# Two orderings changed in a six-stage metaformer kernel: the gate shares of the mixture layer, and TensorE's order in the focal output stage

## The chip, the cores and the metric

One core of a Trainium2 chip runs the whole program. It has five engines that work side by side, each on its own instruction list in order: TensorE (PE in the profile, with its weight loads as PEld), VectorE (DVE), ScalarE (ACT), GpSimd (POOL) and SyncE (SP), which here only issues DMAs. They wait for one another by semaphores. The metric is the device time of one execution in microseconds, and for a kernel the median of its runs.

## The reference

Two transformer-like layers over an activation of 32 images of 56x56 pixels and 128 channels, all in fp32. The second and the fifth stage are the ones that the change touches. In outline:

```
x = x + window_attention(ln(x))                       # stage 1, att
t = t + moe(ln(t))                                    # stage 2, moe: 8 experts, best 2
    probs = softmax(x @ router_w + router_b); top_p, top_i = top_k(probs, 2)
    top_p = top_p / sum(top_p)
    out = sum over the 2 chosen of top_p * (x @ expert_w[e] + expert_b[e])
x = x + focal(ln(x))                                  # stages 3 to 5: foc, conv, mod
    q, ctx, gates = split(x @ Wf + bf)
    ctx_all = sum of gelu(depthwise convolutions of ctx) * gates
    modulator = ctx_all @ Wh + bh
    y = layernorm(q * modulator) * gamma + beta
    out = y @ Wp + bp
t = t + recurrent(ln(t))                              # stage 6, rec, 3136 steps
```

With two chosen experts the normalised shares are sigmoid(l1 - l2) and sigmoid(l2 - l1) of their logits, which is how the kernel makes them.

## The kernel before, in words

The stages run one after the other, and each writes its result to DRAM. Within a stage every engine has a function of its own that walks the steps n = 0, 1, 2, ... and in each step does pieces of work that belong to different tiles (n + 1, n + 10, n - 3, ...): a pipeline written out by hand. The order of the calls within `step` is the order on the engine. `run_steps` unrolls a few steps ahead, then runs a loop whose body holds U steps, and then unrolls the rest. `hold(engine, sem, value, ticks)` waits until a semaphore has reached a value.

**Stage 2 (moe), 112 steps of 7 tiles.** For each tile t, TensorE multiplies by experts 4 to 7 (half 1) and then by experts 0 to 3 (half 0), into one of two PSUM buffers. ScalarE scales the first four results by their gates (`pick`, L730, result `scaled`). GpSimd adds these up in pairs (`pair` L675, `join` L682), and VectorE mixes the other four and adds GpSimd's sum (`mix`, L842, and `add_others`, L880). Between these, VectorE does the routing of the next step in 15 small operations (`route`, L794): operation 7 makes `gap`, the difference of the two best logits, at the end of the mix of tile 2; ScalarE's `shares` (L725) turns it into two sigmoids; operation 12, in the mix of tile 3, reads them. ScalarE's order in a step is pick 0, `front`, pick 1, 2, 3, `shares`, pick 4, `norm`, pick 5, 6.

**Stage 5 (mod), 224 steps: 32 images of 7 parts.** A part passes through these pieces, in this order:
- `turn_context` (PE, L1904): transposes the context of part n + 11 into PSUM `pt`, a single buffer. ScalarE copies it out to `cT` (`context_out`).
- `modulator` (PE, L1914): multiplies `cT` of part n + 10 by Wh into `pm`, which has two buffers. It waits until `gate` of the part two earlier (n + 8) has read its buffer: `hold(pe, gated, n.val(1, -1))`.
- `gate` (VectorE, L1793, three operations): multiplies q by the modulator, part n + 9 in step n. ScalarE squares the result (`square`, part n + 8).
- `project` (PE, L1923): part n + 1, the projection and the sum of squares into `pz` (two buffers). For the first part of an image it waits for all seven gates and squares of that image. It waits also for the residual of the part two earlier.
- VectorE's row of small operations on `pz`: `y_mean` (L1812, the one that waits for `project`), `y_mean_square`, `y_variance`; then GpSimd takes the power -1/2 (`roots`, L1714), and VectorE does the `residual` (L1826).
- VectorE's statistics of the sum, ScalarE's `norm_z` (part n - 2), and TensorE's `gram_of` (L1936, part n - 3), which waits for `norm_z`.

VectorE's order in step n is residual(n), y_mean(n+1), negate(n-2), y_mean_square(n+1), x_variance(n-1), y_variance(n+1), x_parts(n), gate(n+9), x_statistics(n). ScalarE's is context_out(n+11), square(n+8), norm_z(n-2). TensorE's is project(n+1), modulator(n+10), gram_of(n-3), turn_context(n+11). The loop body here is 14 steps (two images); 14 steps stand before the loop, 13 turns of it follow, and 28 steps after it. From step 214 on there is no modulator left to do.

Of the kernel before, what the change touches and what calls it, by code (L numbers as in the profile page):

```python
# [85 lines left out]
def hold(eng, sem, value, ticks):  # L86


    eng.wait_ge(sem, value)
    eng.sem_inc(ticks, 1)  # L90
# [456 lines left out]
def expert_stage(nc, B, x1, router_w, router_b, expert_w, expert_b, erank, ident, x2):  # L547
# [18 lines left out]
    with S.ctx:  # L566
# [141 lines left out]
        def _(act):  # L708
            def front(n, first):
                if first >= 1:  # L710
                    act.wait_ge(expert_done[0], n.val(T, -T))
                    act.sem_inc(ticks, 1)
                for b, (t0, t1) in enumerate(HALVES):
                    act.wait_ge(turned[b], n.val(1, 1))
                    act.activation(xnT[:, n.slot(2), t0:t1, :], px[:, b, 0:(t1 - t0) * P], ACT.Copy).then_inc(xT_out[b], 1)

            def norm(n):
                a = n.slot(2)
                hold(act, nmean_done, n.val(1, 1), ticks)
                for t in range(TP, T):  # L720
                    ins = act.activation(xn[:, a, t, 0:C - 1], xin[:, n.slot(4), t, 0:C - 1], ACT.Identity,
                                         bias=nmean[:, a, t:t + 1], scale=rstd[:, a, t:t + 1])
                ins.then_inc(normed_act, 1)

            def shares(n):  # L725
                act.wait_ge(routing, n.val(ROUTE_OPS, GAP_READY))
                act.activation(share[:, 0, :], gap[:], ACT.Sigmoid, scale=-1.0)
                act.activation(share[:, 1, :], gap[:], ACT.Sigmoid).then_inc(shares_ready, 1)
# [15 lines left out]
            def step(n, first, last):  # L744
                if first == 0:
                    act.wait_ge(filled, 2)
                    norm(n)
                    norm(n + 1)
                    front(n, 0)
                    shares(n)  # L750
                for t in range(T):
                    pick(n, t, first)
                    if last < -1:
                        if t == 0:
                            front(n + 1, first)
                        if t == 3:
                            shares(n + 1)
                    if t == 4 and last < -2:
                        norm(n + 2)
# [819 lines left out]
def focal_output_stage(nc, B, ctx_all, q, x2, Wh, bh, gamma, beta, Wp, bp, ident, x3, gram):  # L1579
# [11 lines left out]
    with S.ctx:  # L1591
# [48 lines left out]
        def image(n):  # L1640

            return Step(n.loop, 2, n.off // NG), n.off % NG
# [251 lines left out]
        def _(pe):  # L1894
# [9 lines left out]
            def turn_context(n, first):  # L1904
                m, c = image(n)
                if c == 0:
                    hold(pe, c_in[m.slot(2)], m.turn(2, 32, 32), ticks)
                if first >= 1:
                    hold(pe, cT_out, n.val(), ticks)
                for t in range(GRP):  # L1910
                    ins = pe.transpose(pt[:, t * TOK:(t + 1) * TOK], cin[:, m.slot(2), :, GRP * c + t], idn[0:TOK, 0:TOK])  # L1911
                ins.then_inc(turned, 1)

            def modulator(n, first):  # L1914
                if first >= 2:
                    hold(pe, gated, n.val(1, -1), ticks)
                hold(pe, cT_out, n.val(1, 1), ticks)
                pe.matmul(pm[:, n.slot(2), 0:COLS8], wh[:], cT[:, n.slot(2), :], start=True, stop=True).then_inc(modulated, 1)
# [4 lines left out]
            def project(n, first):  # L1923
                m, c = image(n)
                b = n.slot(2)
                if c == 0:
                    hold(pe, gated, m.val(NG, NG), ticks)
                    hold(pe, squared, m.val(NG, NG), ticks)
                if first >= 2:
                    hold(pe, x3_made, n.val(1, -1), ticks)  # L1930
                for t in range(GRP):
                    pe.matmul(pz[0:TOK, b, t, 0:C + 1], tile_of(yT, m, c, t), wpx[:], start=True, stop=True)  # L1932
                    ins = pe.matmul(pz[0:TOK, b, t, C + 1:C + 2], tile_of(sq, m, c, t), mean[:, 0:1], start=True, stop=True)
                ins.then_inc(projected, 1)
# [8 lines left out]
            def step(n, first, last):  # L1943
                if first == 0:
                    for k in range(11):
                        turn_context(n + k, k)
                        if k:
                            modulator(n + k - 1, k - 1)
                    project(n, 0)
                if last < -1:  # L1950
                    project(n + 1, first + 1)
                if last < -10:
                    modulator(n + 10, first + 10)
                if first >= 3:
                    gram_of(n - 3, first - 3, last - 3)
                if last < -11:
                    turn_context(n + 11, first + 11)
                if last == -1:
                    for k in (2, 1, 0):
                        gram_of(n - k, first - k, last - k)  # L1960
# [405 lines left out]
```

## Time and profile before

| what | value |
| --- | --- |
| median of 3 runs (lowest, highest) | 9456.41 us (9445.12, 9456.43) |
| the profiled execution's own time | 9445.12 us |
| its span in the profile | 9443.3 us |
| PE busy over the span | 8386.2 us (89%) |
| DVE busy | 6369.2 us (67%) |
| POOL busy | 5663.9 us (60%) |
| ACT busy | 4563.4 us (48%) |
| mean granted TensorE clock | 0.965 |
| stretch of the moe stage, 1843 to 3830 us | DVE busy 1813.86 of 1987 us |
| stretch of the mod stage, 6340 to 7567 us | PE busy 1012.59, DVE 895.94 of 1227 us |

Busy shares are means over stages with different limits. What a stage waits for is read from its own rows, in the section on rows below. A row of a timeline has the start, the time from the first start to the last end of what is merged into it, the engine, line, operation and tiles, how many instructions it merges, and in square brackets the idle time of the engine ahead of it with what ended that.

### The profile page before, as it was taken

To read this page: it belongs to the slowest core of one execution; us is meant where nothing else is said; L and a number is where in the kernel's file an instruction comes from. 1 tells how busy PE (TensorE), PEld (TensorE's weight loads), DVE (VectorE), ACT (ScalarE), POOL (GpSimd) and SP (SyncE) were. 2 spreads that over 40 slices of the span, in tenths; PEclk is the share of its full clock that TensorE was granted. 3 is DMA by queue.
4 is the path that set the end of the run, shared out by engine and by line. 5 is a ranking of instruction groups with operands and counts; after the bars stand their busy time and mean duration, and the time that the engine had idled before them with its cause. 6 is when DMAs were issued, how large, how long until landed. Compare 5 with 4: busy or idle time off the path is not lost. (4 is left out here: it accounts for less than half of the span.)

```text
span 9443.3 us, 326092 instructions
## 1 busy us (share of the span) xinstructions
PE 8386.2 (89%) x109727; PEld 5271.9 (56%) x109727; DVE 6369.2 (67%) x21703; ACT 4563.4 (48%) x12677; POOL 5663.9 (60%) x6830
## 2 busy tenths in 40 slices
PE   7999999798888898688699999987888888888888
PEld 6777777644444444466355555546777745555554
DVE  8999999799999999787255555547777722222222
ACT  5666666555555555688233333334444433333333
POOL 8999999788888888677122222215555544444444
PEclk9999999899999999899799999999888889999999
DMA  1222222111111111688444444438777712222222
GB/s 53 58 58 58 58 58 58 53 55 52 55 51 55 51 55 53 173 270 266 140 151 147 170 151 147 169 105 180 171 176 172 156 51 56 56 57 56 56 56 54
DMA packets 798451, 960.01 MB, mean 102 GB/s; under 512 B 323882, under 2 KB 662635, under 8 KB 774380
## 3 DMA queue, kind: packets, MB, share of 16 engines
q1 hardware_dynamic: 798060, 956.25, 35.5%
q14 instruction: 323, 2.65, 0.1%
q8 instruction: 68, 1.11, 0.0%
HBM read 576.90 MB, written 455.45 MB: 109 GB/s over the span
## 5 line engine op out<-in xcount | busy, mean ns | idle before, releaser
L945 PE MATMUL moe_pe_out<-moe_we,moe_xnT 128*128 128x512 f32 x3136 | 1523.5, 619 | 197.9 <-DVE moe_acc L839 188.2
L1550 PE MATMUL conv_pc<-conv_c,conv_toep 128*128 128x432 f32 (+1 forms) x3584 | 1371.4, 535 | 0.0
L741 ACT ACTIVATE moe_scaled<-moe_pe_out,moe_gate 128x128 f32<-128x128 f32 x3136 | 895.0, 368 | 749.4 <-PE moe_pe_out L945 747.7
L1412 POOL TENSOR_TENSOR conv_g<-conv_c,conv_gate 128x896 f32<-128x896 f32 x128 | 365.5, 2855 | 1476.1 <-DVE conv_out L1513 1371.0
L2112 ACT ACTIVATE rec_yT<-rec_ph 128x32 f32<-128x32 f32 x3136 | 620.1, 198 | 1240.0 <-PE rec_ph L2233 1240.0
L945 PEld LDWEIGHTS moe_pe_out<-moe_we,moe_xnT 128*128 128x128 f32 x3136 | 557.9, 195 | 993.0 <-issue 986.4
L282 POOL TENSOR_SCALAR att_xn<-att_xin,att_mv,att_rstd 128x128 f32<-128x128 f32 x1024 | 1006.6, 998 | 54.2 <-POOL att_rstd L278 54.2
L2233 PE MATMUL rec_ph<-rec_yT,rec_vt 128*32 128x32 f32 x25080 | 842.7, 207 | 196.8 <-ACT rec_yT L2112 121.9
L1550 PEld LDWEIGHTS conv_pc<-conv_c,conv_toep 128*128 128x128 f32 x3584 | 671.9, 190 | 602.7 <-issue 602.7
L2159 DVE COPY rec_xT<-rec_pin 128x512 f32<-128x512 f32 x196 | 135.6, 692 | 1240.8 <-PE rec_pin L2205 1240.8
L2233 PEld LDWEIGHTS rec_ph<-rec_yT,rec_vt 128*32 128x32 f32 x25080 | 494.4, 108 | 649.3 <-ACT rec_yT L2112 610.0
L2264 PE MATMUL rec_p_idle<-rec_idle_x,rec_idle_w 128*32 128x256 bf16 (+1 forms) x9408 | 717.1, 298 | 0.0
L679 POOL TENSOR_TENSOR moe_paired<-moe_scaled 128x256 f32<-128x256 f32 x784 | 587.4, 749 | 208.2 <-ACT moe_scaled L741 192.9
L1719 POOL TENSOR_TENSOR mod_rstd<-mod_var,mod_halfneg 112x8 f32<-112x8 f32 x226 | 372.2, 1647 | 529.7 <-DVE mod_var L1823 340.0
L2087 POOL TENSOR_SCALAR rec_xn<-rec_xin,rec_mv,rec_rstd 128x127 f32<-128x127 f32 x784 | 635.2, 824 | 41.5 <-POOL rec_rstd L2084 41.5
L1446 ACT ACTIVATE conv_c<-conv_pc,conv_gap 64x448 f32<-64x448 f32 x512 | 322.4, 630 | 634.7 <-PE conv_pc L1550 629.9
L2082 POOL TENSOR_SCALAR rec_rstd<-rec_mv 128x4 f32<-128x4 f32 x196 | 45.7, 233 | 892.5 <-DVE rec_mv L2154 863.6
L1438 ACT ACTIVATE conv_c<-conv_pc,conv_gap 128x448 f32<-128x448 f32 x512 | 296.9, 631 | 484.8 <-PE conv_pc L1550 484.8
L1550 PE MATMUL conv_pc<-conv_cin,conv_toep 128*128 128x448 f32 x1024 | 419.4, 551 | 102.6 <-DMA conv_toep<-rows_dram 99.9
L672 POOL TENSOR_SCALAR moe_xn<-moe_xin,moe_mv,moe_rstd 128x127 f32<-128x127 f32 x560 | 486.3, 869 | 0.4 <-POOL moe_rstd L666 0.4
L1932 PE MATMUL mod_pz<-mod_wpx,mod_yT 128*112 128x129 f32 x1792 | 402.5, 321 | 87.3 <-DVE mod_xin L1833 43.9
L1743 ACT ACTIVATE mod_cT<-mod_pt 128x448 f32<-128x448 f32 x224 | 121.9, 544 | 608.2 <-PE mod_pt L1911 608.2
(202 smaller groups left out, 20274.7 us busy)
## 6 DMA issues: line engine op xcount, KB each, us to landing
conv_toep<-rows_dram SPq DMA_DIRECT2D x32, 2304.0 KB, 14.0
c<-foc_cs SPq DMA_DIRECT2D x32, 1856.0 KB, 15.4
conv_cin<-c SPq DMA_DIRECT2D x32, 1856.0 KB, 9.1
ctx_all<-conv_out SPq DMA_DIRECT2D x32, 1792.0 KB, 6.6
att_xin<-x_windows SPq DMA_DIRECT2D x512, 98.0 KB
x<-att_x1s SPq DMA_DIRECT2D x1024, 49.0 KB
moe_xin<-x SPq DMA_DIRECT2D x112, 448.0 KB, 3.5
x<-moe_acc SPq DMA_DIRECT2D x112, 448.0 KB, 2.7
```

The lines of the kernel that those rows point to most:

```text
L282: ins = pool.tensor_scalar(xn[:, a, t, :], xin[:, s, t, :], mv[:, a, t, 0:1], rstd[:, a, t:t + 1], ALU.subtract, ALU.mult)
L672: pool.tensor_scalar(xn[:, a, t, 0:C - 1], xin[:, n.slot(4), t, 0:C - 1], mv[:, a, t, 0:1], rstd[:, a, t:t + 1], ALU.subtract, ALU.mult).t ...
L679: pool.tensor_tensor(paired[:, b, :, :], scaled[:, b, 0:2, :], scaled[:, b, 2:4, :], ALU.add)\
L741: ins = act.activation(scaled[:, b, e, :], pe_out[:, b, 1, e * C:(e + 1) * C], ACT.Identity, scale=g)
L945: pe.matmul(pe_out[:, b, half, :], xnT[:, n.slot(2), t, :], we[:, half * 4:half * 4 + 4, :].rearrange("d e c -> d (e c)"), start=True, sto ...
L1550: ins = pe.matmul(pc[k][:, half, 0:HALF * wide].rearrange("p (b i) -> p b i", i=wide)[:, :, i0:i1], w, tile[:, b, i0 + away:i1 + away], st ...
L1719: pool.tensor_tensor(rstd[:, n.slot(2), :], var[:, n.slot(2), :], halfneg[0:TOK, :], ALU.pow).then_inc(rstd_done, 1)
L1932: pe.matmul(pz[0:TOK, b, t, 0:C + 1], tile_of(yT, m, c, t), wpx[:], start=True, stop=True)
L2087: ins = pool.tensor_scalar(xn[:, a, t, 0:C - 1], xin[:, n.slot(4), t, 0:C - 1], mv[:, a, t, 0:1], rstd[:, a, t:t + 1], ALU.subtract, ALU.mult)
L2112: act.activation(yT[:, a, cs], ph[:, a, cs], ACT.Sigmoid).then_inc(moved, 1)
L2233: ins = pe.matmul(ph[r:r + 32, n.slot(2), cs], vt[:, r:r + 32], before, start=False, stop=True, skip_group_check=True)
L2264: pe.matmul(p_idle[r:r + 32, 0:384 if t >= 2 * SUB else 256], idle_w[:, r:r + 32], idle_x[:, 0:384 if t >= 2 * SUB else 256], start=True, ...
```

## The change

In the moe stage ScalarE's `shares(n + 1)` is called after pick 2 and no longer after pick 3. In the mod stage TensorE's `modulator(n + 10)` and `turn_context(n + 11)` are called ahead of `project(n + 1)` and `gram_of(n - 3)`. No operation is added or removed.

```diff
@@ ScalarE, moe stage
                     if last < -1:
                         if t == 0:
                             front(n + 1, first)
-                        if t == 3:
+                        if t == 2:
                             shares(n + 1)
@@ TensorE, mod stage
                     project(n, 0)
+                if last < -10:
+                    modulator(n + 10, first + 10)
+                if last < -11:
+                    turn_context(n + 11, first + 11)
                 if last < -1:
                     project(n + 1, first + 1)
-                if last < -10:
-                    modulator(n + 10, first + 10)
                 if first >= 3:
                     gram_of(n - 3, first - 3, last - 3)
-                if last < -11:
-                    turn_context(n + 11, first + 11)
```

TensorE in the mod stage, the end of one step and the start of the next, before: `mod_pz` is written by `project`, `mod_pm` by `modulator`, `mod_pg` by `gram_of` and `mod_pt` by `turn_context`.

```order
L1932 MATMUL mod_pz<-mod_wpx,mod_yT 112x129
L1933 MATMUL mod_pz<-mod_mean,mod_sq 112x1
L1918 MATMUL mod_pm<-mod_cT,mod_wh 128x448
L1939 MATMUL mod_pg<-mod_z 128x129 x4
L1911 MATMUL mod_pt<-mod_idn,mod_cin 128x112 x4
L1932 MATMUL mod_pz<-mod_wpx,mod_yT 112x129
L1933 MATMUL mod_pz<-mod_mean,mod_sq 112x1
```

The same place of the changed kernel:

```order
L1932 MATMUL mod_pz<-mod_wpx,mod_yT 112x129
L1933 MATMUL mod_pz<-mod_mean,mod_sq 112x1
L1939 MATMUL mod_pg<-mod_z 128x129 x4
L1918 MATMUL mod_pm<-mod_cT,mod_wh 128x448
L1911 MATMUL mod_pt<-mod_idn,mod_cin 128x112 x4
L1932 MATMUL mod_pz<-mod_wpx,mod_yT 112x129
L1933 MATMUL mod_pz<-mod_mean,mod_sq 112x1
```

The modulator's product, with its wait for `gate`, stood behind the four pairs of the projection of the same step; now it and the transposes stand ahead of them, and the products of `gram_of` stand last.

ScalarE in the moe stage, a piece of the difference: `moe_scaled` is written by four operations of one pick, `moe_share` by `shares`.

```order
 L715 ACTIVATE moe_xnT<-moe_px 128x512
 L715 ACTIVATE moe_xnT<-moe_px 128x384
+L741 ACTIVATE moe_scaled<-moe_pe_out,moe_gate 128x128 x8
+L727 ACTIVATE moe_share<-moe_gap 128x7
+L728 ACTIVATE moe_share<-moe_gap 128x7
+L741 ACTIVATE moe_scaled<-moe_pe_out,moe_gate 128x128 x8
+L721 ACTIVATE moe_xn<-moe_xin,moe_nmean,moe_rstd 128x127 x2
 L741 ACTIVATE moe_scaled<-moe_pe_out,moe_gate 128x128 x12
```

After `front` two picks (1 and 2) now stand ahead of the shares and two (3 and 4) behind them, where there were three and one.

## Rows read from the trace of the kernel before

**Rows 1.** Busy time by stretch: us, PE, PEld, DVE, ACT, POOL busy, PEclk, DMA share, GB/s.

```profile
1843.00:3830.00 1987.00, 1741.51 (x5488) 832.65 (x5488) 1813.86 (x8067) 1105.48 (x3809) 1610.14 (x2357) 0.96 0.16 54
6340.00:7567.00 1227.00, 1012.59 (x6718) 845.90 (x6719) 895.94 (x4486) 572.54 (x1344) 651.00 (x456) 0.88 0.76 170
```

**Rows 2.** Waits of the mod stage, 6400 to 7560 us: total us, times, longest.

```profile
PE mod_pg L1939 <- ACT mod_z L1758: 78.4, 173, 0.6
PE mod_pz L1932 <- ACT mod_sq L1749: 43.4, 28, 1.6
```

**Rows 3.** Timeline of PE in a steady mod step.

```profile
6971.89 1.13 PE L1939 MATMUL mod_pg<-mod_z 112*128 112x129 f32 x8 [0.46 <-ACT mod_z L1758]
6972.85 0.63 PE L1911 MATMUL mod_pt<-mod_idn,mod_cin 112*128 112x112 f32 x4
6973.31 0.39 PE L1932 MATMUL mod_pz<-mod_wpx,mod_yT 128*112 128x129 f32 x2
...
6974.91 1.00 PE L1918 MATMUL mod_pm<-mod_cT,mod_wh 128*128 128x448 f32 x2
```

**Rows 4.** Timeline of DVE: residuals of step 0, of step 214 and of the next.

```profile
6408.52 1.13 DVE L1833 SCALAR_TENSOR_TENSOR mod_xin<-mod_pz,mod_rstd,mod_xin 112x128 f32<-112x128 f32 x4 [2.10 <-POOL mod_rstd L1719]
...
7521.21 1.10 DVE L1833 SCALAR_TENSOR_TENSOR mod_xin<-mod_pz,mod_rstd,mod_xin 112x128 f32<-112x128 f32 x4
...
7525.09 1.13 DVE L1833 SCALAR_TENSOR_TENSOR mod_xin<-mod_pz,mod_rstd,mod_xin 112x128 f32<-112x128 f32 x4
```

**Rows 5.** Timeline of DVE at the stage's start: one gate.

```profile
6401.57 1.06 DVE L1807 SCALAR_TENSOR_TENSOR mod_yT<-mod_pm,mod_hcol,mod_qT 128x224 f32<-128x224 f32 x3 [3.45 <-DMA mod_qT<-q]
```

**Rows 6.** Timeline of PE at the stage's start: modulators, and transposes behind one.

```profile
6402.92 0.99 PE L1918 MATMUL mod_pm<-mod_cT,mod_wh 128*128 128x448 f32 x2 [1.42 <-DVE mod_yT L1807]
...
6407.01 1.00 PE L1918 MATMUL mod_pm<-mod_cT,mod_wh 128*128 128x448 f32 x2
6407.85 0.61 PE L1911 MATMUL mod_pt<-mod_idn,mod_cin 112*128 112x112 f32 x4
```

**Rows 7.** Timeline of DVE in a step where VectorE waits for the projection.

```profile
6504.39 0.16 DVE L1814 COPY mod_mean_y<-mod_pz 112x4 f32<-112x4 f32 x1 [2.53 <-PE mod_pz L1933]
...
6506.06 1.05 DVE L1807 SCALAR_TENSOR_TENSOR mod_yT<-mod_pm,mod_hcol,mod_qT 128x224 f32<-128x224 f32 x3
```

**Rows 8.** Timeline of PE in that step, and in two stretches of low clock.

```profile
6501.83 0.44 PE L1932 MATMUL mod_pz<-mod_wpx,mod_yT 128*112 128x129 f32 x2 [1.60 <-ACT mod_sq L1749]
...
6504.11 1.84 PE L1918 MATMUL mod_pm<-mod_cT,mod_wh 128*128 128x448 f32 x2
...
6924.89 0.95 PE L1911 MATMUL mod_pt<-mod_idn,mod_cin 112*128 112x112 f32 x4
6925.63 0.61 PE L1932 MATMUL mod_pz<-mod_wpx,mod_yT 128*112 128x129 f32 x2
...
6992.51 0.74 PE L1932 MATMUL mod_pz<-mod_wpx,mod_yT 128*112 128x129 f32 x2 [2.90 <-DVE mod_xin L1833]
...
6995.73 1.84 PE L1918 MATMUL mod_pm<-mod_cT,mod_wh 128*128 128x448 f32 x2
```

**Rows 9.** Busy time by stretch, as rows 1: behind the wait of 1.60 us.

```profile
6502.80:6506.20 3.40, 3.40 (x13) 2.58 (x14) 1.70 (x10) 0.17 (x1) 0.73 (x1) 0.50 0.50 121
```

**Rows 10.** Timeline of DVE where a turn of the loop begins.

```profile
6991.23 1.13 DVE L1833 SCALAR_TENSOR_TENSOR mod_xin<-mod_pz,mod_rstd,mod_xin 112x128 f32<-112x128 f32 x4 [6.43 <-issue]
```

**Rows 11.** Timeline of ACT, then PE, then POOL in a moe step.

```profile
2820.41 1.14 ACT L741 ACTIVATE moe_scaled<-moe_pe_out,moe_gate 128x128 f32<-128x128 f32 x4 [0.57 <-PE moe_pe_out L945]
2822.31 0.21 ACT L727 ACTIVATE moe_share<-moe_gap 128x7 f32<-128x7 f32 x1 [0.76 <-DVE moe_gap L820]
...
2825.43 4.84 PE L945 MATMUL moe_pe_out<-moe_we,moe_xnT 128*128 128x512 f32 x10 [1.13 <-DVE moe_acc L839]
...
2830.77 0.73 POOL L679 TENSOR_TENSOR moe_paired<-moe_scaled 128x256 f32<-128x256 f32 x1 [0.58 <-ACT moe_scaled L741]
```

**Rows 12.** VectorE's additions of GpSimd's sums: ns min/median/max, first and last start.

```profile
L884 DVE TENSOR_TENSOR moe_acc<-moe_acc,moe_others x784: 271/280/835, 1881.5 to 3812.0; 128x128 f32<-128x128 f32 x196
```

## The prediction

> **What bounds the kernel now.** I read the page for the stages, then the busy time of the two stretches that the change touches, then the waits of each, and last the timelines of single steps, engine by engine. A change of about 0.2% (19 us) is what a measurement of this kernel can tell from none.
>
> In the moe stage the reader is to see VectorE busy 1813.86 of 1987 us, more than any other engine [rows 1]: only what makes VectorE wait, or slows its operations, moves this stage. In the mod stage no engine is full: PE 1012.59 and DVE 895.94 of 1227 us [rows 1], so the step is set by a ring of waits. A steady step on PE is the modulator's 1.00 us, 0.46 us of waiting for norm_z, 0.96 for gram_of (6971.89 to 6972.85), 0.46 for the transposes and 1.60 for project [rows 3], together 4.48 us. That wait makes 78.4 us over 173 times; the other one, for the last square at the first part of an image, makes 43.4 us over 28 times [rows 2]. VectorE alone would need 3.88 us: that is the distance of two residuals at step 214, where the modulators have ended [rows 4]. PE alone would need 3.86 us: the sum above without the wait, and with 0.84 for the modulator, since a follower that needn't wait starts so soon [rows 6].
>
> **The change in the mod stage: what goes.** Project now stands behind modulator and transposes, so by the time it runs ScalarE has long been given its transposes and made the squares; gram_of gets last place, some microseconds behind norm_z. Both waits of rows 2 go: 78.4 + 43.4 = 122 us at most.
>
> **What comes.** The wait of the modulator has been harmless: modulator(n+10) needs gate(n+8), which VectorE does in its step n-1, and before the change a whole project stood ahead of it on PE. Now that wait stands at the head of PE's step, and queued behind it are transposes, project(n+1) and gram_of. VectorE's step n needs project(n+1) for its second piece, y_mean(n+1), and its next gate comes only seven pieces later. So a ring closes within one step: gate(n+8), modulator(n+10), turn_context(n+11), project(n+1), y_mean(n+1), gate(n+9). Before, the ring through the modulator went round once in two steps. Its length, with PE at full clock:
> - gate's end to the modulator's start: the gate of rows 5 ends at 6401.57 + 1.06 = 6402.63, the waiting modulator starts at 6402.92 [rows 6]: 0.29 us.
> - modulator until the transposes start: 6407.01 to 6407.85, 0.84 us [rows 6].
> - transposes until project starts: 0.46 us; project until the next thing on PE starts: 1.60 us [rows 3].
> - from there to y_mean: 6504.11 [rows 8] to 6504.39 [rows 7], 0.28 us. The 2.53 us in that row are what VectorE's wait for a late project looks like.
> - y_mean to gate, 1.67 us, and the gate, 1.06 us [rows 7, 5].
>
> The sum is 6.20 us, against 4.48 us now and 3.88 us of VectorE's own. VectorE then waits 6.20 - 3.88 = 2.32 us for project in each step, and PE idles 6.20 - 3.86 = 2.34 us ahead of each modulator.
>
> **The clock on top.** PE's idle time has a price of its own here. After the idle 1.60 us of rows 8 the granted clock was 0.50 for a stretch [rows 9], that is 1.2 in place of 2.4 GHz. In such stretches project takes 6992.51 to 6995.73, 3.22 us, the transposes 0.74 us, and the modulator 1.84 in place of 1.00 us end to end, so 1.68 until its follower starts [rows 8]. The three links are 5.64 us in place of 2.90, and the ring is 6.20 + 2.74 = 8.94 us if they all ran so. An idle time of 2.34 us in every step is longer than the 1.60 us that did it once per image. The clock should then fall in every step and rise again in its busy part. Between 6.20 and 8.94 I take the middle, half of the three links at low clock: 7.57 us a step.
>
> The Trainium skill, page "TensorE: Matmul & The Clock Gate", section "Terms", prices low clock at the time spent in it times one half; with the 3.40 us of rows 9 in each step that would be 1.70 us, a step of 7.90 us and, by the formula below, an estimate of 10,056 us. Rows 8 agree with its one half (3.22 against 1.60 us); but a part of the low stretch would lie in PE's idle time, where it costs nothing, so my value stays lower.
>
> **Sum for the stage.** From the residual of step 0 to that of step 214 the 214 steps with a modulator take 7521.21 - 6408.52 = 1112.7 us before [rows 4]. The change makes it 214 steps of s us, and 13 turns of the loop. At a turn VectorE stands still 6.43 us for want of instructions [rows 10], during which the ring's wait, s - 3.88, is hidden, so a turn costs 6.43 - (s - 3.88). With s = 7.57: 1620.0 + 13 x 2.74 = 1655.6, which is 543 us more. The last ten steps have no modulator and stay. The stages behind start later and are otherwise the same. With s = 6.20: 1326.8 + 13 x 4.11 = 1380.2, or 267 more. With s = 8.94: 1913.2 + 13 x 1.37 = 1931.0, or 818 more.
>
> **The change in the moe stage.** The shares wait for gap, which is not there earlier than before; ScalarE now waits for it ahead of pick 3. Pick 3 moves from 2820.41 to 2822.31 + 0.21 = 2822.52, by 2.1 us, and ends 1.14 later, at 2823.66 [rows 11]. Who is late then? Queued behind it is pick 4, which starts no earlier than this today. PE's half 1 of tile 5 needs the results of pick 3; five halves take 4.84 us, so it would end by 2824.63, and half 0 of tile 5, which VectorE needs, starts only at 2825.43, after 1.13 us of waiting for VectorE [rows 11]. GpSimd's pairing of tile 3 is the last that is moved, and its idle 0.58 us ahead of 2830.77 [rows 11] takes up a part. There is no gain either: the shares start with gap as before. I cost it at zero. If the cover were gone, pick 3's delay would cost 111 x 2.1 = 233 us.
>
> What is left is collisions: VectorE's additions of GpSimd's sums take 280 ns at the median and up to 835 [rows 12], the long ones while GpSimd works on SBUF. Shifting GpSimd for three tiles of seven (336 additions) re-deals them; if one in six more or fewer were held up by 0.55 us, that is 31 us either way. The Trainium skill, page "SBUF — State Buffer", section "SBUF: two separate sides", calls the port that the two engines share "an exclusive lock, not a bandwidth split"; by it alone the sign of this is open, without it the shift would cost nothing, and the 835 ns agree with a lock.
>
> **Sum.** 9445.1 (the profiled execution's own time, 2 us over its span) + 543 + 0 = 9988 us. The median of the runs is 11 us above that execution; I say 9990.
>
> **Rivals.**
> - The ring without the clock. For it: the first link of the low stretch may begin late, behind the links that matter. Against: the idle time is longer than any that is now free of it in a steady step (0.46 us). 9445 + 267 = 9712.
> - The clock low nearly throughout, because 2.34 us of idle time come again before it has settled. For it: even with all of PE's work doubled, 7.72 us, a step of 8.94 us has 1.2 us of idle time. Against: long busy stretches bring the clock back within each image today. 9445 + 818 = 10,263.
> - The other side, faster: the two waits of rows 2 go and the ring does not close, since VectorE's gate is done before PE asks. It decides if the gate comes 2.32 us earlier in VectorE's row than I have it. In the rows the gate stands 1.67 us behind y_mean [rows 7], and this order is not changed. 9445 - 122 = 9323.
> - The moe cover is gone on top of the forecast, 233 us: PE's and GpSimd's idle times of rows 11 are not there in other steps. 10,220.
> - No change within 0.2%: the ring closes, but PE gains as much elsewhere; nothing in the rows has that size.
>
> **How the numbers follow.** Forecast 0.68, ring at full clock 0.10, clock low throughout 0.12, moe cover gone 0.05, faster 0.03, no change 0.02. The range reaches from the ring at full clock, 9715, to 10,200, and leaves out most of the low-clock case, the moe case and the last two: some 2 in 10. Slower by over 0.2%: 0.95. Within: 0.02. Faster: 0.03.
>
> **What would show each step.** PE's largest wait in the mod stage is then the modulator's (L1918) for VectorE's yT (L1807), over 200 times and some 1 to 2.3 us each; VectorE waits at L1814 for project in nearly every step, and the waits of rows 2 are gone. Two residuals are 6.2 to 9 us apart and the granted clock of the stage is 0.6 to 0.8, from 0.88. In the moe stage ScalarE waits for gap about 0.76 + 1.14 = 1.9 us in each step and the stretch is as long as before within 31 us. I am wrong if the modulator waits seldom, if steady steps stay under 5 us, or if the clock stays up; the last would put the time near 9712.

## The result: 8% slower, most of it in the mod stage

The changed kernel takes 10,207.59 us (median of 4 runs, 10,199.72 to 10,211.29), the kernel before in the same comparison 9455.26: a ratio of 1.080, 95% interval [1.0778, 1.0815]. I had said 9990, and at most 10,200. The direction and the ring were right. How much of the ring runs at low clock was not, and with it the price: 218 us too small. Of these, 159 lie in the 214 steps of the mod stage (702 us more in place of 543) and some 41 in the moe stage. Another 8 come from its base: it was added to the profiled execution's 9445 us and took in 2 of the 11 us by which the median lies above that.

Stage by stage, from the first to the last operation of each in the two traces (us):

| stage | before | after | difference |
| --- | --- | --- | --- |
| att | 1832.9 | 1834.7 | +1.8 |
| moe | 1968.8 | 2010.1 | +41.3 |
| foc | 658.5 | 661.5 | +3.0 |
| conv | 1853.4 | 1853.1 | -0.3 |
| mod | 1218.6 | 1927.5 | +708.9 |
| rec | 1863.2 | 1863.6 | +0.4 |

The traces of runs 1 and 3 to 8 below, which leave the moe stage as it was before, have it at 1972.6 to 1979.2 us. So of the 41 us at least 31 are the change's.

The page of the changed kernel: the granted clock in 40 slices, and two groups of instructions of the mod stage with their idle time at the end.

```profile
PEclk9999999999999998989999999666666669999999
...
L1918 PE MATMUL mod_pm<-mod_cT,mod_wh 128*128 128x448 f32 x448 | 389.5, 971 | 447.7 <-DVE mod_yT L1807 447.7
...
L1814 DVE COPY mod_mean_y<-mod_pz 112x4 f32<-112x4 f32 x224 | 36.2, 162 | 838.1 <-PE mod_pz L1933 838.1
```

Eight slices in a row stand at 6: that is the mod stage. The modulator waits for the gate and y_mean waits for project, as forecast. The busy time by stretch of the changed kernel, first moe and then mod (columns as in [rows 1]):

```profile
1843.00:3870.00 2027.00, 1791.75 (x5488) 819.50 (x5488) 1860.63 (x8067) 1088.17 (x3809) 1616.97 (x2357) 0.96 0.16 53
6396.00:8324.00 1928.00, 1445.45 (x6724) 1203.98 (x6724) 895.97 (x4484) 595.24 (x1345) 650.10 (x456) 0.62 0.48 107
```

In the mod stage VectorE does the same work as before (895.94 us in [rows 1]) in 709 us more. TensorE is busy 433 us more for the same products, and the granted clock fell from 0.88 to 0.62. In the moe stage VectorE itself is busy 47 us more (1813.86 in [rows 1]).

The waits of the changed kernel in the mod stage (total us, times, longest), where [rows 2] stood before:

```profile
DVE mod_mean_y L1814 <- PE mod_pz L1933: 835.5, 208, 4.9
...
PE mod_pm L1918 <- DVE mod_yT L1807: 447.7, 215, 6.5
```

And one turn of the ring in the timeline of the changed kernel, first PE, then DVE (start, time, idle time ahead in brackets):

```profile
7033.91 1.83 PE L1918 MATMUL mod_pm<-mod_cT,mod_wh 128*128 128x448 f32 x2 [2.24 <-DVE mod_yT L1807]
7035.53 0.95 PE L1911 MATMUL mod_pt<-mod_idn,mod_cin 112*128 112x112 f32 x4
7036.28 0.64 PE L1932 MATMUL mod_pz<-mod_wpx,mod_yT 128*112 128x129 f32 x2
...
7039.39 2.07 PE L1939 MATMUL mod_pg<-mod_z 112*128 112x129 f32 x8
7042.78 1.83 PE L1918 MATMUL mod_pm<-mod_cT,mod_wh 128*128 128x448 f32 x2 [1.32 <-DVE mod_yT L1807]
```

```profile
7039.68 0.16 DVE L1814 COPY mod_mean_y<-mod_pz 112x4 f32<-112x4 f32 x1 [4.76 <-PE mod_pz L1933]
...
7041.35 1.04 DVE L1807 SCALAR_TENSOR_TENSOR mod_yT<-mod_pm,mod_hcol,mod_qT 128x224 f32<-128x224 f32 x3
```

Read it round: modulator 7033.91, transposes 7035.53, project 7036.28 to 7039.39, y_mean 7039.68, gate 7041.35 to 7042.39, the next modulator 7042.78. That is 8.87 us, link by link the low-clock ring of the forecast (8.94). The busy time by stretch over this step has a granted clock of 0.50:

```profile
7034.00:7042.90 8.90, 7.58 (x31) 6.39 (x31) 3.80 (x20) 2.65 (x6) 2.92 (x3) 0.50 0.60 115
```

Steady steps are steps 14 to 209 without the two around each border of 14 steps, where the loop's turns lie. By the distance of two residuals, 76 of these 168 are over 8.6 us, 78 between 7.5 and 8.6, and 14 under 7; the mean is 8.34.

### The profile page after: what moved, and what is told of

It reads as the page before. It is cut to its first block and busy times, and to the rows that moved or that the text cites. A ratio compares the mean times of both kernels' runs of the same rounds, so it can differ in the third digit from the quotient of the medians.

```text
span 10198.2 us, 326079 instructions
## 1 busy us (share of the span) xinstructions
PE 8869.0 (87%) x109727; PEld 5616.9 (55%) x109727; DVE 6418.7 (63%) x21703; ACT 4565.8 (45%) x12677; POOL 5604.3 (55%) x6830
## 5 line engine op out<-in xcount | busy, mean ns | idle before, releaser
L945 PE MATMUL moe_pe_out<-moe_we,moe_xnT 128*128 128x512 f32 x3136 | 1573.8, 625 | 188.9 <-DVE moe_acc L839 147.9
L741 ACT ACTIVATE moe_scaled<-moe_pe_out,moe_gate 128x128 f32<-128x128 f32 x3136 | 884.8, 377 | 507.0 <-PE moe_pe_out L945 505.2
L282 POOL TENSOR_SCALAR att_xn<-att_xin,att_mv,att_rstd 128x128 f32<-128x128 f32 x1024 | 869.7, 860 | 54.3 <-POOL att_rstd L278 54.3
L1918 PE MATMUL mod_pm<-mod_cT,mod_wh 128*128 128x448 f32 x448 | 389.5, 971 | 447.7 <-DVE mod_yT L1807 447.7
L679 POOL TENSOR_TENSOR moe_paired<-moe_scaled 128x256 f32<-128x256 f32 x784 | 596.7, 761 | 216.4 <-ACT moe_scaled L741 216.0
L1758 ACT ACTIVATE mod_z<-mod_xin,mod_nmean,mod_rstd 112x128 f32<-112x128 f32 x896 | 368.8, 482 | 523.6 <-DVE mod_nmean L1859 488.5
L1814 DVE COPY mod_mean_y<-mod_pz 112x4 f32<-112x4 f32 x224 | 36.2, 162 | 838.1 <-PE mod_pz L1933 838.1
L1932 PE MATMUL mod_pz<-mod_wpx,mod_yT 128*112 128x129 f32 x1792 | 558.1, 411 | 0.0
```

The source lines that it names most:

```text
L282: ins = pool.tensor_scalar(xn[:, a, t, :], xin[:, s, t, :], mv[:, a, t, 0:1], rstd[:, a, t:t + 1], ALU.subtract, ALU.mult)
L679: pool.tensor_tensor(paired[:, b, :, :], scaled[:, b, 0:2, :], scaled[:, b, 2:4, :], ALU.add)\
L741: ins = act.activation(scaled[:, b, e, :], pe_out[:, b, 1, e * C:(e + 1) * C], ACT.Identity, scale=g)
L945: pe.matmul(pe_out[:, b, half, :], xnT[:, n.slot(2), t, :], we[:, half * 4:half * 4 + 4, :].rearrange("d e c -> d (e c)"), start=True, sto ...
```

## The experiments

The kernel before was run beside each group; its medians there were 9461.73, 9468.82, 9464.84 and 9461.87 us.

**1. TensorE's order alone** (the diff's second part, without the first).

> Only the reordering of TensorE in the mod stage; the shares stay behind pick 3. Theory (each edit acts in its own stage): the mod stage alone is longer, by the 709 us that its first-to-last-operation length grew in the trace of the changed kernel (1218.6 to 1927.5 us), so about 9455 + 709 = 10,164 us, and the moe stage is back at 1969 us. Rival (the 41 us more in the moe stage are nothing of the shares, but a difference between two executions): then this run too shows a moe stage of some 2010 us in part of its executions, and the time is 10,164 to 10,207.

Measured: 10,166.37 us (10,158.69 to 10,183.81), ratio 1.073 [1.0695, 1.0764]. The moe stage is 1977.7 us in its trace, the mod stage 1944.6. The two edits act each in its own stage, and the sum of the two is the change. Busy time of its mod stage (columns as in [rows 1]):

```profile
6362.00:8307.00 1945.00, 1468.53 (x6724) 1221.69 (x6724) 895.77 (x4484) 595.52 (x1345) 650.12 (x456) 0.61 0.48 106
```

**2. The shares alone** (the diff's first part).

> Only the shares moved ahead of pick 3; TensorE's order in the mod stage as before. Theory (GpSimd's pairs come 1.2 to 1.8 us later for three tiles of seven and more of VectorE's additions fall on GpSimd's work): 41 us slower, 9496 us, with the addition of the odd part (L878) at 411 ns in the mean where it was 348. Rival (my forecast, pick 3 covered and the collisions only dealt anew): within 31 us either way, most likely 9455. Rival (the cover is gone): 9455 + 233 = 9688, with PE waiting for the scaled results of pick 3.

Measured: 9498.79 us (9486.93 to 9538.85), ratio 1.0035 [1.0019, 1.0051]; moe stage 2008.9 us, L878 at 409 ns. So there is a real price of some 30 to 40 us, which I had set to zero (the interval of the ratio alone allows 18 to 48), and it is far from the 233 of a cover that is gone.

**3. Transposes ahead of project, the modulator left behind it.**

```diff
+                if last < -11:
+                    turn_context(n + 11, first + 11)
                 if last < -1:
                     project(n + 1, first + 1)
                 if last < -10:
                     modulator(n + 10, first + 10)
                 if first >= 3:
                     gram_of(n - 3, first - 3, last - 3)
-                if last < -11:
-                    turn_context(n + 11, first + 11)
```

> Shares as before; TensorE's order in the mod stage is turn_context(n+11), project(n+1), modulator(n+10), gram_of(n-3): the transposes move ahead of project, the modulator does not. Theory (the ring closes because the modulator with its wait for the gate stands ahead of project; the transposes alone wait for nothing late): no ring, and ScalarE has its transposes early, so the two waits of 78.4 and 43.4 us go: about 9455 - 122 = 9333 us, steady steps of 3.9 to 4.1 us. Rival (anything put ahead of project delays y_mean and closes a ring): the 0.46 us of the transposes at least are added to each of 214 steps, 9455 + 98 = 9553 or more. Rival (the DMA engines, 0.93 to 0.95 busy in steady steps, bound the stage next): some 9420.

Measured: 9343.51 us (9342.47 to 9346.58), ratio 0.986 [0.9833, 0.9896], faster than before. No ring: it is the modulator's place that closes it, not the transposes'. The number came out as expected, but not all of its reason did. From residual 0 to residual 214 it is 117 us less (995.5 against 1112.7). The steady steps gave only 168 x (4.80 - 4.66) = 24 us of it. The two steps around each border of 14 steps gave 15 x (15.68 - 9.83) = 88; at 12 of the 15 borders a turn makes VectorE wait. Two things make up most of the 88: VectorE's idle time at the turns is 52 us less (81.2 against 28.8), and its wait for project in these steps, 32.5 us before, is gone. Waits in the mod stage of this run:

```profile
DVE mod_mean_y L1814 <- PE mod_pz L1933: 107.9, 53, 5.3
...
PE mod_pt L1911 <- DMA mod_cin<-ctx_all: 86.3, 23, 15.6
...
DVE mod_xin L1833 <- issue: 28.8, 12, 2.7
```

Of before, the line that answers to the last is this:

```profile
DVE mod_xin L1833 <- issue: 81.2, 12, 8.6
```

The waits of [rows 2] are gone; TensorE's wait for the context's load takes the place of a part of them. VectorE's idle time at a turn, up to 8.6 us and 81.2 in total before, is 28.8 in total here, although VectorE's program is the same. The profile names no releaser for it (`issue`), but in each of the 12 stops of either trace one packet of the instruction queue (8 KB) starts, 2.1 to 2.9 us ahead of the stop's end. So I take it for a wait for instructions. The packet starts 2.9 to 5.8 us into the stop before the change and 0.1 to 0.5 us into it in this run. In five stops of each trace the DMA share is 1.06 to 1.08 before and 0.62 to 0.76 here, so the fetch seems to queue behind data; no run varies that alone.

**4. The changed kernel's order on TensorE, with the gate moved up on VectorE.**

```diff
                 residual(n)
+                if last < -9:
+                    gate(n + 9, first + 9)
                 if last < -1:
                     y_mean(n + 1)
...
                 x_parts(n)
-                if last < -9:
-                    gate(n + 9, first + 9)
                 x_statistics(n)
```

> Shares as before; TensorE's order as in the changed kernel (modulator, transposes, project, gram), but VectorE does gate(n+9) right behind residual(n), ahead of y_mean(n+1), so that the gate no longer waits behind project. Theory (it is the ring gate - modulator - transposes - project - y_mean - gate): the ring is open, the modulator's wait vanishes and the clock stays up. The gate no longer stands between y_variance and the next residual, where it covered GpSimd's power of 1.65 us: from y_variance's end to the residual are 2.1 us (6971.96 to 6974.05 in the trace before), of which x_parts and x_statistics cover 1.15, so a step is 3.88 + 0.95 = 4.8 us, the stage about as before, 9440 to 9480 us. Rival (a modulator at the head of PE's step stalls it whatever VectorE's order): still 8 us a step, over 10,100 us.

Measured: 9473.45 us (9466.27 to 9519.12), ratio 1.001 [0.9996, 1.003]: 693 us of 705 are given back by moving three operations on another engine. TensorE's order is the bad one still; so what costs is the ring, and not the modulator's place as such. DVE's timeline in this run:

```profile
6972.39 1.12 DVE L1833 SCALAR_TENSOR_TENSOR mod_xin<-mod_pz,mod_rstd,mod_xin 112x128 f32<-112x128 f32 x4 [0.72 <-POOL mod_rstd L1719]
6973.43 1.05 DVE L1807 SCALAR_TENSOR_TENSOR mod_yT<-mod_pm,mod_hcol,mod_qT 128x224 f32<-128x224 f32 x3
6974.38 0.15 DVE L1814 COPY mod_mean_y<-mod_pz 112x4 f32<-112x4 f32 x1
...
6977.25 1.13 DVE L1833 SCALAR_TENSOR_TENSOR mod_xin<-mod_pz,mod_rstd,mod_xin 112x128 f32<-112x128 f32 x4 [0.72 <-POOL mod_rstd L1719]
```

Residual to residual is 4.86 us, by the wait for GpSimd's power that was expected. One part missed: the modulator still waits for the gate, 220.9 us over 187 times. TensorE is now simply the faster engine, at 3.86 us of work, and waits its spare 1.0 us there. The clock stayed up through it: over the mod stage it is 0.91 (0.88 before the change, [rows 1]).

```profile
6354.00:7593.00 1239.00, 980.63 (x6724) 846.89 (x6724) 888.59 (x4484) 593.64 (x1345) 651.00 (x455) 0.91 0.75 167
```

**5 and 6. Filling TensorE's idle time.** Five or two products that wait for nothing, behind gram_of; nobody reads their result. One more, which opens their accumulation, runs once at the start of the stage (not shown).

```diff
+                for _ in range(5):
+                    pe.matmul(pg[:, 256:256 + C], wh[:], wp[:], start=False, stop=False, skip_group_check=True)
```

> Shares as before; TensorE's order as in the changed kernel, and behind gram_of five extra products Wh x Wp of 128 columns into unused columns of the PSUM bank pg, which wait for nothing: about 1.0 us of work at full clock, 2.0 us at low clock, in the time in which TensorE waits for the gate. Theory (the ring is 6.20 us long at full clock, and the 8.9 us of most steps are that ring at low clock, which TensorE's idle time brings on): with the idle time partly filled the clock stays up, steps are 6.2 us, the stage 267 us longer than before, 9455 + 267 = 9722 us, with a granted clock over 0.9 in the stage. Rival (the clock falls anyway, or the length of the step has nothing to do with it): TensorE then has 7.72 + 2.0 = 9.7 us of work in a step at low clock, 214 x 9.7 in place of 1113 us, some 10,400 us. Rival (part of the time): in between, over 9900.

> As the run with five extra products, but with two (about 0.4 us at full clock, 0.8 at low). At low clock TensorE then has 7.72 + 0.8 = 8.5 us of work in a step, still less than the ring's 8.94, so the filler costs nothing by itself: any change of the time is the clock's. Theory (the clock falls by the share of idle time, which is 1.9 us of 6.2 in place of 2.3): between, the time is somewhere from 9784 (clock up) to 10,166 us (clock as without a filler), and I say 10,050. Rival (only the length of one idle piece counts, and 1.9 us is longer than the 1.60 us that brought the clock down before the change): 10,166, as without a filler.

Measured: 9784.12 us with five (2 runs, ratio 1.032 [1.0284, 1.0365]), 9870.52 with two (2 runs, 1.041 [1.0362, 1.0458]), against 10,166 without. Busy time of the mod stage, with five and then with two (columns as in [rows 1]; the granted clock is the third number from the end):

```profile
6358.00:7904.00 1546.00, 1198.95 (x8966) 1068.11 (x8966) 894.30 (x4484) 595.28 (x1345) 649.41 (x455) 0.95 0.61 134
```

```profile
6361.00:7991.00 1630.00, 1140.75 (x7622) 977.52 (x7622) 893.98 (x4484) 595.50 (x1345) 650.05 (x456) 0.88 0.58 127
```

More work made the run 382 us shorter. A step in the run with five, on PE:

```profile
7123.42 0.99 PE L1918 MATMUL mod_pm<-mod_cT,mod_wh 128*128 128x448 f32 x2 [1.13 <-DVE mod_yT L1807]
7124.24 0.61 PE L1911 MATMUL mod_pt<-mod_idn,mod_cin 112*128 112x112 f32 x4
7124.69 0.39 PE L1932 MATMUL mod_pz<-mod_wpx,mod_yT 128*112 128x129 f32 x2
...
7126.29 1.14 PE L1939 MATMUL mod_pg<-mod_z 112*128 112x129 f32 x8
7127.27 1.28 PE L1960 MATMUL mod_pg<-mod_wp,mod_wh 128*128 128x128 f32 x10
```

Here each link has its full-clock length (transposes after 0.82, project after 0.45, done after 1.60), and the steps are 6.26 us where the forecast's full-clock ring was 6.20. The mean of steady steps is 6.53: a few stay at low clock, and others take 6.6 us. With two products it is 6.98, most steps 6.26 and about every third 7.7 to 8.2. I had guessed 10,050 for that run; 0.4 us of filler gave back three quarters of what 1.0 us did.

**7. Transposes ahead of the waiting modulator, both ahead of project.**

```diff
+                if last < -11:
+                    turn_context(n + 11, first + 11)
+                if last < -10:
+                    modulator(n + 10, first + 10)
                 if last < -1:
                     project(n + 1, first + 1)
```

> Shares as before; TensorE's order is turn_context(n+11), modulator(n+10), project(n+1), gram_of(n-3): as in the changed kernel, but with the transposes ahead of the waiting modulator. Theory (the ring's length is the sum of what stands between gate and gate): the transposes leave the ring, which is 5.74 us at full and 8.20 us at low clock; with 0.82 of the TensorE links at low clock, as in the changed kernel, 7.76 us a step, the stage 581 us longer than before, about 10,035 us. Rival (the transposes run in the shadow of the wait anyway): as with the reordering alone, 10,166. Rival (less idle time in one piece keeps the clock up): 5.74 us a step, 9630.

Measured: 10,035.34 us (2 runs), ratio 1.059 [1.0546, 1.0633]. The steady mean is 7.58 us, three quarters of the way from 5.74 to 8.20. What leaves the ring leaves the step, 0.76 us less than in the changed kernel. The modulator's wait ended with the gate 144 times (162.5 us), and with ScalarE's copy of the context 70 times (96.4 us), so a second way round comes in that my ring does not have. TensorE is busy for much of this stage, and the clock is low all the same:

```profile
6358.00:8146.00 1788.00, 1493.99 (x6724) 1269.59 (x6724) 896.81 (x4484) 596.03 (x1345) 650.78 (x456) 0.60 0.52 116
```

**8. The loads earlier, on top of run 3.** SyncE issues the context and q loads at part 5 for the image three later, in place of part 0 for two later.

> TensorE's order turn_context, project, modulator, gram_of as in the run with the transposes first; besides, SyncE issues the loads of context and q for an image two steps earlier (at part 5 of an image for the image three later, in place of part 0 for two later). In that run TensorE waited 77.7 us for the context's load in 22 of 32 images, and the two steps around it took 6.8 and 5.3 us in place of 3.9. Theory (latency of the load): the wait goes, up to 32 x 4.3 = 138 us. Bound: the stage moves 208.6 MB, 1043 us at the highest 200 GB/s that a slice of the page shows, so the stage of 1106 us ends no lower than that: 9343 - 60 = 9283 us. Rival (the DMA engines already set the pace): no gain, 9343.

Measured: 9337.43 us (9333.29 to 9379.65), ratio 0.987 [0.9828, 0.9904]: the same as run 3 (9343.51). Most of TensorE's wait for the load went, and GpSimd waited for the load of the residual input in its place (112.1 us, 27 times). The rival, that the DMA traffic as a whole sets the pace there, fits better than the latency; no run tells whether it is the bytes or their order. The bound of 1043 us is softer than I put it: slices of run 3's mod stage move up to 214 GB/s, not 200 at most.

**9. ScalarE delayed ahead of pick 3, the shares left where they were.**

```diff
                 for t in range(T):
+                    if t == 3 and last < -1:
+                        for h in range(2):
+                            act.activation(junk[:, h, :], we[:].rearrange("d e c -> d (e c)"), ACT.Copy)
                     pick(n, t, first)
```

> The order of both stages is that of before (shares behind pick 3); ScalarE gets two extra copies of 128x1024 elements into a tile that nobody reads, some 2.1 us, ahead of pick 3 in each moe step. Pick 3 and so GpSimd's pairs of tiles 3 to 5 come as late as with the shares ahead of pick 3. Theory (the 41 us of the moe stage come from GpSimd's phase against VectorE's additions): about as much slower, 9455 + 41 = 9496 us, within 20 us, and the addition of the odd part (L878) again at about 410 ns in the mean. Rival (they come from the place of the shares themselves, whose result part waits for, or from ScalarE's order): no change, 9455.

Measured: 9489.19 us (9470.44 to 9522.94), ratio 1.0016 [0.9994, 1.0038]. By the ratio alone this is not told apart from no change. Its moe stage is 1992.9 us, 24 more than before, and VectorE's busy time in it grew by 23. Against the 1972.6 to 1979.2 us of the traces with an unchanged moe stage it is 14 to 20 more. So a later pick 3 alone costs something, but L878 was 380 ns and not 410, L884 fell from 393 to 351, and part (L822 before) rose from 302 to 447. By tile, L878 of the changed kernel grew at tiles 3, 4 and 5 (from 300, 431 and 291 ns to 463, 599 and 450), and in this run at tile 2 (from 303 to 518). So the delay did not put GpSimd into the same phase: the run shows that a shift of it costs time, and not that this shift makes the 41 us.

**10 and 11. One operand of the addition in PSUM,** on top of run 3, with the shares ahead of pick 3 and behind it.

```diff
+        podd = S.ps("podd", [P, 4, C])
...
-                gated(n, t, 3, odd[:, b, :])
+                gated(n, t, 3, podd[:, b, :], onto=odd[:, b, :])
...
-                dve.tensor_tensor(a, a, odd[:, b, :], ALU.add).then_inc(joined, 1)
+                dve.tensor_tensor(a, a, podd[:, b, :], ALU.add).then_inc(joined, 1)
```

> Mod stage as in the run with the transposes first (9343 us). In the moe stage the shares stand ahead of pick 3, as in the changed kernel; besides, the second sum of the odd part is written to an unused PSUM bank, so that the addition acc + odd (L878) has one operand in PSUM. The operations that have one (L839) took 331 to 353 ns in the trace before, in every one of 2352; the two additions with both operands in SBUF took 271 to 835. Theory (the 41 us are VectorE's additions held up by GpSimd): L878 is no longer held up and takes some 340 ns in place of 411, 784 x 0.07 = 55 us less; the time is within 10 us of the next run's, which differs from this one in the place of the shares alone. Rival (the 41 us come from a later pick 3 and whoever waits for it): 41 us above the next run.

> As the run before this one in the list (mod stage with the transposes first, second sum of the odd part in PSUM), but with the shares behind pick 3, as before the change. Theory: L878 takes some 340 ns in place of 354, so 11 us less than with the transposes first alone, 9332 us. It could cost instead, if writing the second sum to PSUM is slower than to SBUF (the rows show no such write next to one to SBUF of the same kind): then by 784 x the difference.

Measured: 9323.08 us with the shares ahead (9322.68 to 9372.02), 9309.43 behind (9299.68 to 9355.09), ratios 0.983 [0.9799, 0.9868] and 0.983 [0.9786, 0.9875]. VectorE's groups in the moe stage (busy us, mean ns) of before and of the changed kernel:

```profile
L878 DVE TENSOR_TENSOR moe_acc<-moe_acc,moe_odd 128x128 f32<-128x128 f32 x784 | 272.6, 348 | 0.5 <-DVE moe_acc L839 0.5
```

```profile
L878 DVE TENSOR_TENSOR moe_acc<-moe_acc,moe_odd 128x128 f32<-128x128 f32 x784 | 322.1, 411 | 0.5 <-DVE moe_acc L839 0.5
L884 DVE TENSOR_TENSOR moe_acc<-moe_acc,moe_others 128x128 f32<-128x128 f32 x784 | 311.5, 397 | 6.3 <-issue 6.1
```

and of run 10 the two groups, then the additions' ns min/median/max:

```profile
L884 DVE TENSOR_TENSOR moe_acc<-moe_acc,moe_others 128x128 f32<-128x128 f32 x784 | 328.3, 419 | 6.0 <-issue 5.9
...
L878 DVE TENSOR_TENSOR moe_acc<-moe_acc,moe_podd 128x128 f32<-128x128 f32 x784 | 214.9, 274 | 0.5 <-DVE moe_acc L839 0.5
...
L878 DVE TENSOR_TENSOR moe_acc<-moe_acc,moe_podd x784: 266/274/291, 1927.0 to 3839.2; 128x128 f32<-128x128 f32 x196
```

With one operand in PSUM none of 784 additions is held up: 291 ns at most, where 822 was the longest before and 827 in the changed kernel. The step to PSUM beat my 340 ns as well. The difference that the place of the shares makes went from 41 us in the stage to 19 (1951.4 against 1932.1), and to 14 in the medians, whose ranges overlap. I had expected 10 at most: with L878 out of reach, more of it fell on L884 and part (419 and 426 ns with the shares ahead, 305 and 277 behind). VectorE's waits for PE at L837 are no part of the 41 us: 18.1 before, 14.4 after.

**12. Both additions with an operand in PSUM,** on top of run 11.

```diff
+                if first >= 1 or t >= 2:
+                    hold(dve, mixed, n.val(T, t - 1), ticks)
                 gated(n, t, 3, podd[:, b, :], onto=odd[:, b, :])
...
-                dve.tensor_tensor(a, a, podd[:, b, :], ALU.add).then_inc(joined, 1)
+                dve.tensor_tensor(podd[:, b, :], podd[:, b, :], a, ALU.add).then_inc(joined, 1)
...
-                dve.tensor_tensor(a, a, others[:, b, :], ALU.add).then_inc(mixed, 1)
+                dve.tensor_tensor(a, podd[:, b, :], others[:, b, :], ALU.add).then_inc(mixed, 1)
```

> As the run with the transposes first, the second sum of the odd part in PSUM and the shares behind pick 3 (9309 us); besides, the first addition writes its result over that sum in PSUM, and the second one adds GpSimd's sum to it and writes to SBUF, so that both additions have one operand in PSUM. Theory (VectorE's operations of this kind are held up by GpSimd only where both operands lie in SBUF): the second addition (L884) takes the 274 ns that the first one has now, in place of 305 in the mean, at most 784 x 0.031 = 24 us less: 9285 us. Rival (the hold-ups are dealt anew among VectorE's small routing operations, whose two operands lie in SBUF, and a write to PSUM costs 10 ns more, as 350 against 340 ns showed): the gain is eaten up, 9309 or a little more.

Measured: 9381.3 us (9376.38 to 9433.88), ratio 0.992 [0.9893, 0.9948]: 72 us slower than run 11, a miss. The additions are short (L886, the second, at 279 ns), but the moe stage is 20 us longer (1952.3), with more time in the small routing operations, the sum that makes the gate at 335 ns where run 11 had 235 and part at 358 where it had 277. The added `hold` has a share in this: VectorE is idle 18.7 us ahead of the write to PSUM where it was 3.8, and waits 47.5 us for TensorE at L837 where it waited 33.2. The rest is in the mod stage, which this run does not touch: 1171.6 us against 1114.8. Its waits there:

```profile
DVE mod_mean_y L1816 <- issue: 76.0, 12, 7.9
```

At 12 turns of the loop VectorE again stands up to 7.9 us for want of instructions, with an instruction packet in each stop and the DMA share at 1.08 to 1.12 in three of them; the two steps around a border take 15.3 us, as before the change (15.7), where run 3 had 9.8. The steady steps are as short as in run 3 (4.58 us against 4.66).

## Why the prediction was right or wrong, step by step

- **What goes (the waits of rows 2): right.** They are not in the changed kernel's waits, and it is worth little beside the rest.
- **The ring: right, link by link.** 8.87 us in a low-clock step against 8.94, 6.26 in a full-clock step (run 5) against 6.20. Run 4 opens it by VectorE's order, run 3 by TensorE's, and run 7 shortens it by one link.
- **The share of low clock: wrong, and this is the step that failed.** I had the clock fall in every step and come back in its busy part, half of the links each. The trace shows steady steps of 8.34 us in the mean, (8.34 - 6.20) / 2.74 = 0.78 of the links at low clock. In the timeline above TensorE rests 2.24 and then 1.32 us ahead of two modulators, and the granted clock of the step between them is 0.50 throughout: the busy part of a step did not bring it back. With 8.34 in my own formula the stage is 214 x 8.34 + 13 x (6.43 - 4.46) = 1810.4; measured from residual 0 to residual 214: 1815.1. The 8.34 is read from the same trace, so this tests only how the formula puts steps and turns together; that held, its input did not. My rival of a clock low throughout, 818 more, was nearer (702 more) and had got 0.12. Reason against it had been that long busy stretches bring the clock back within each image today. But here TensorE is busy from 7033.91 to 7041.46 without a pause, 7.55 us, all of it at 0.50. In the step behind it the last products of project have their full-clock length again. So the same order goes both ways, low more often than not, and no run shows what decides it.
- **The rule of the Trainium skill** (page "TensorE: Matmul & The Clock Gate", section "Terms": time at low clock times one half) agrees again. The three links of the step above take 5.48 us (7033.91 to 7039.39) at 0.50, and half of that is the 2.7 us by which the step is longer than 6.20. My estimate by that rule, 7.90 us a step, was low because I fed it with the 3.40 us of rows 9.
- **The turns of the loop: nearly right.** The two steps around a border of 14 steps take 19.2 us in the mean of 15, 2.6 more than two steady ones; the formula had 2.0.
- **The moe cover: right as to who waits, wrong as to nothing being paid.** PE's wait for scaled results (L741) is 31 us in the whole stage, and GpSimd's for them 216.0 us where it was 192.9; a cover that is gone would have cost 233. But I had the collisions at 31 us either way around zero, and they are +31 to +41. The term was undersized and without a sign: I had counted one kind of addition, L884, which moved by 4 us. Some 50 us came on L878, where 334 of 784 additions took over 60 ns more than the shortest (174 before), each of them while GpSimd had an operation running, and 23 on L815, less 23 on L811, L809 and L822. That it is the port of VectorE and GpSimd is shown as far as run 10 goes: take one operand off SBUF and the hold-ups of that operation are gone, while those of the others stay. The page "SBUF — State Buffer", section "SBUF: two separate sides", of the Trainium skill has the port as a lock that a VectorE operation with two SBUF inputs takes part in against a GpSimd one that reads SBUF; runs 10 and 11 agree, with 291 and 290 ns at most for one input in PSUM. Why this phase collides more than the other was not settled.
- **ScalarE's wait for gap:** I said 1.9 us a step, it is 350.5 / 112 = 3.1. ScalarE's waits for PE (747.7 us before, 505.2 after) have moved there too. Nothing hangs on it.

## What to carry to other kernels

An in-order engine that meets a wait at the head of its step passes it on to all that stands behind it: before moving such an instruction, follow its wait round and see whether it comes back within the same step. Where TensorE's waiting comes back in every step, price the ring at low clock too: here a full-clock ring of 6.2 us with 2.3 us of waiting ran 0.78 of its links at low clock, while 1.0 us of waiting in 4.86 (run 4) left the clock up. In this ring, work that waits for nothing was cheaper than the gap it filled. The best kernel here leaves the modulator behind project, puts only the transposes ahead, keeps the shares behind pick 3 and has one operand of the first addition in PSUM: 9309 us, 1.7% [1.3, 2.1] faster than before.

## What the runs showed of the hardware that I had not expected

- **The granted clock beside TensorE's idle time.** Over the mod stage it is 0.95 with five products in the gap (run 5), 0.88 with two (run 6), and 0.61 with none (run 1). I had not expected 0.4 us of products to move it so far. The share of idle time alone does not order the runs: in run 7 TensorE is busy 1493.99 of 1788 us, as large a share as before the change (1012.59 of 1227), at 0.60 where it was 0.88. At low clock the same products fill more of the time.
- **VectorE's additions by operands.** 128x128 with both operands in SBUF: 271 to 835 ns. With one in PSUM and the result in SBUF: 265 to 292 (L878 of runs 10 and 11, L886 of run 12). Writing the multiply-add's result to PSUM costs 350 against 341 ns.
- **Loop turns.** The same VectorE program stands 81.2 us for instructions in the mod stage of before and 28.8 in run 3. A run that adds instructions to run 11 in the moe stage alone (run 12) pays 76 us at another instruction of the mod stage. The 52 us between before and run 3 are under half of that run's gain of 117. The stops are long where the instruction packet starts late, and in those whose DMA share is given above that is where the DMA engines are full. No run here varied it alone.
- **The attention stage,** which no run touches, took 1830.9 to 1836 us in most profiled executions and 1876.5 and 1878.0 in those of runs 2 and 10.
